# A decoder's last feed-forward in another order, without clips, and with its layer norm's root as a power on GpSimd

## What was changed

The reciprocal root of the last layer norm is an addition and a power of -0.5 on GpSimd; ScalarE's `last_rstd` and its explicit load of a table set (`exp_tables`) in this part are gone. The clips of rounded rows and rounded products on VectorE are gone: TensorE turns what ScalarE rounded. The addition to x signals by itself (`x1_read`), ahead of the statistics, and the turns wait for that. The rows of groups 2 and 3 are both turned in bank 7; the down products of tiles 0, 1 and of the later even tiles use bank 6, those of the later odd tiles bank 7. The order of the queues of ScalarE, TensorE and VectorE is another, and the row scales of groups 0 and 1 (`t_gsc`, `t_usc`) come ahead of a softmax division.

```diff
         def xt_bank(g):
-            return tiles2(g if g < 2 else 4 + g)
+            return tiles2(g if g < 2 else 7)
+
+        def down_at(t):
+            return ps[:, 6 if t < 2 else 6 + t % 2, 0:D]
...
         # GpSimd
+            for g in range(4):
+                r = rstd[:, 2 * g:2 * g + 2]
+                pool.wait_ge(sem("ln_var"), 4 * 5 + g + 1)
+                step.on(pool.tensor_tensor(r, mv[:, 2 * g:2 * g + 2, 1], eps_col.to_broadcast([128, 2]), ALU.add))
+                pool.wait_ge(step.sem, step.n)
+                pool.tensor_tensor(r, r, root_col.to_broadcast([128, 2]), ALU.pow).then_inc(sem("ln_rstd"), 1)
...
         # ScalarE
-                if (it, at) == (5, "end"):
-                    last_rstd(0)
-                    last_rstd(1)
...
             gated(3)
-            exp_tables()
-            last_rstd(2)
             rounded(1)
+            turned_products(0)
             rounded_rows(2)
-            last_rstd(3)
-            turned_products(0)
+            turned_rows(2)
+            turned_products(1)
             rounded(2)
-            turned_rows(2)
             gated(4)
-            turned_products(1)
+            turned_products(2)
             rounded_rows(3)
             rounded(3)
-            turned_products(2)
             gated(5)
             turned_rows(3)
-            rounded(4)
             turned_products(3)
-            for s in range(6, NT + 2):
-                if s < NT:
-                    gated(s)
-                if s <= NT:
-                    rounded(s - 1)
+            for s in range(6, NT):
+                rounded(s - 2)
+                gated(s)
                 turned_products(s - 2)
+            for t in (NT - 2, NT - 1):
+                rounded(t)
+                turned_products(t)
...
         # TensorE
             def turn_rows(g):
-                pe.wait_ge(sem("t_xc"), g + 1)
+                pe.wait_ge(sem("t_xr"), g + 1)
                 if g == 0:
-                    pe.wait_ge(sem("ln_var"), 4 * 5 + 2)
+                    pe.wait_ge(sem("x1_read"), 2)
                 if g == 2:
                     pe.wait_ge(sem("x1_free_act"), TURNS[1][("o", 7, 3)][2])
+                if g == 3:
+                    pe.wait_ge(sem("t_xT"), 3)
...
             def turn_products(t):
-                pe.wait_ge(sem("t_clip"), t + 1)
+                pe.wait_ge(sem("t_round"), t + 1)
                 if t >= 1:
                     pe.wait_ge(sem("t_hT"), t)
-                else:
-                    pe.wait_ge(sem("ln_var"), 4 * 5 + 4)
                 for k in range(HB):
+                    if t == 0 and k % 4 == 0:
+                        pe.wait_ge(sem("x1_read"), 3 + k // 4)
...
             def down(t):
                 pe.wait_ge(sem("t_hT"), t + 1)
                 if t == 0:
                     pe.wait_ge(sem("t_wq"), 12)
-                if t < 2:
-                    pe.wait_ge(sem("t_xT"), 3 + t)
+                if t == 0:
+                    pe.wait_ge(sem("x1_free_act"), TURNS[1][("o", 7, 3)][2])
+                elif t == 3:
+                    pe.wait_ge(sem("t_xT"), 4)
                 else:
-                    pe.wait_ge(sem("y_done"), t - 1)
+                    pe.wait_ge(sem("y_done"), t if t < 3 else t - 1)
...
             up(3)
             turn_products(0)
+            turn_products(1)
             turn_rows(2)
-            turn_products(1)
             gate(4)
             up(4)
             down(0)
+            turn_products(2)
             gate(5)
-            turn_products(2)
+            down(1)
+            up(5)
             turn_rows(3)
-            for s in range(5, NT + 3):
-                if s < NT:
-                    up(s)
-                if s + 1 < NT:
-                    gate(s + 1)
-                if s <= NT + 1:
-                    turn_products(s - 2)
-                if s == 5:
-                    down(1)
-                down(s - 3)
+            turn_products(3)
+            for s in range(6, NT):
+                gate(s)
+                down(s - 4)
+                up(s)
+                turn_products(s - 2)
+            down(4)
+            turn_products(6)
+            down(5)
+            down(6)
+            turn_products(7)
+            down(7)
...
         # VectorE
             def added_rows(g):
                 dve.wait_ge(sem("x1_out"), g + 1)
-                after(dve.tensor_tensor(x[:, 2 * g:2 * g + 2, :], tiles2(g), x[:, 2 * g:2 * g + 2, :], ALU.add))
+                dve.tensor_tensor(x[:, 2 * g:2 * g + 2, :], tiles2(g), x[:, 2 * g:2 * g + 2, :], ALU.add)\
+                    .then_inc(sem("x1_read"), 1)
+
+            def row_stats(g):
+                dve.wait_ge(sem("x1_read"), g + 1)
...
-            def clipped_rows(g):
+            def row_scales(g):
                 c = slice(2 * g, 2 * g + 2)
                 dve.tensor_scalar(t_gsc[:, c], t_xsc[:, c], ws[:, 0:1], None, ALU.mult)
                 dve.tensor_scalar(t_usc[:, c], t_xsc[:, c], ws[:, 1:2], None, ALU.mult).then_inc(sem("t_sc"), 1)
-                dve.wait_ge(sem("t_xr"), g + 1)
-                dve.tensor_scalar(t_xr[:, c, :], t_xr[:, c, :], MAGIC + 127.0, MAGIC - 128.0, ALU.min, ALU.max)\
-                    .then_inc(sem("t_xc"), 1)
...
-            def clipped(t):
-                dve.wait_ge(sem("t_round"), t + 1)
-                dve.tensor_scalar(t_r[t % 2], t_r[t % 2], MAGIC + 127.0, MAGIC - 128.0, ALU.min, ALU.max)\
-                    .then_inc(sem("t_clip"), 1)
...
                 if (it, at) == (6, "divide"):
                     scaled_rows(0)
                     scaled_rows(1)
-                if (it, at) == (6, "end"):
-                    clipped_rows(0)
-                    clipped_rows(1)
+                    row_scales(0)
+                    row_scales(1)
...
             product(0)
             product(1)
             added_rows(2)
-            clipped(0)
+            row_stats(2)
             product(2)
+            added_rows(3)
             scaled_rows(2)
-            added_rows(3)
-            clipped(1)
-            clipped_rows(2)
+            row_stats(3)
+            row_scales(2)
             product(3)
             scaled_rows(3)
-            clipped(2)
-            product(4)
-            clipped_rows(3)
-            clipped(3)
-            result(0)
-            for s in range(5, NT + 3):
-                if s < NT:
-                    product(s)
-                if s <= NT:
-                    clipped(s - 1)
-                if s == 5:
-                    result(1)
-                result(s - 3)
+            row_scales(3)
+            for s in range(4, NT):
+                result(s - 4)
+                product(s)
+            for t in range(NT - 4, NT):
+                result(t)
```

More of the change, by code:

```diff
@@ L233, in program @@
         t_xsc, t_xrs, t_hsc, t_hrs, t_gsc, t_usc, t_dsc = [small[:, 8 * i:8 * i + 8] for i in (3, 4, 6, 7, 8, 9, 10)]
-        magic_col, unmagic_col = small[:, 40:41], small[:, 41:42]
+        magic_col, unmagic_col, root_col = small[:, 40:41], small[:, 41:42], small[:, 42:43]
         def tiles2(a):
@@ L937, in _ @@
             ln_turned(4, 1)
[L939 to L943, removed]
             def rounded_rows(g):
@@ L1716, in down @@
                     pe.wait_ge(sem("t_wq"), 12)
-                if t < 2:
-                    pe.wait_ge(sem("t_xT"), 3 + t)
+                if t == 0:
+                    pe.wait_ge(sem("x1_free_act"), TURNS[1][("o", 7, 3)][2])
+                elif t == 3:
+                    pe.wait_ge(sem("t_xT"), 4)
                 else:
-                    pe.wait_ge(sem("y_done"), t - 1)
+                    pe.wait_ge(sem("y_done"), t if t < 3 else t - 1)
                 for k in range(HB):
-                    last = pe.matmul(ps[:, 6 + t % 2, 0:D], t_hqT[t % 2][:, k, :], t_down_q[:, k, :],
+                    last = pe.matmul(down_at(t), t_hqT[t % 2][:, k, :], t_down_q[:, k, :],
                                      start=(k == 0), stop=(k == HB - 1))
@@ L1822, in _ @@
                 dve.memset(head_rows[32 * a:32 * a + 1, a:a + 1], 1.0)
+            dve.memset(root_col, -0.5)
             dve.memset(magic_col, MAGIC)
@@ L2208, in product @@
                 after(dve.tensor_tensor(t_dsc[:, c], t_hsc[:, c], ws[:, 2:3], ALU.mult))
-            def clipped(t):
-                dve.wait_ge(sem("t_round"), t + 1)
-                dve.tensor_scalar(t_r[t % 2], t_r[t % 2], MAGIC + 127.0, MAGIC - 128.0, ALU.min, ALU.max)\
-                    .then_inc(sem("t_clip"), 1)
             def result(t):
                 dve.wait_ge(sem("t_dn"), t + 1)
-                dve.scalar_tensor_tensor(out=x[:, t, :], in0=ps[:, 6 + t % 2, 0:D], scalar=t_dsc[:, t:t + 1],
+                dve.scalar_tensor_tensor(out=x[:, t, :], in0=down_at(t), scalar=t_dsc[:, t:t + 1],
                                          in1=x[:, t, :], op0=ALU.mult, op1=ALU.add).then_inc(sem("y_done"), 1)
@@ L2222, in beside_x1 @@
                     added_rows(0)
```

(2 more changed lines are left out.)

## The program it belongs to

```python
def _layernorm(x, axis=-1, eps=1e-05):
    m = jnp.mean(x, axis=axis, keepdims=True)
    v = jnp.var(x, axis=axis, keepdims=True)
    return (x - m) / jnp.sqrt(v + eps)
...
    def _L1_ffn_ref(x, w_gate, w_up, w_down):       # 256 -> 1024 -> 256
        def _quant_weight(w):
            scale = jnp.mean(jnp.abs(w)) + EPS
            return (jnp.clip(jnp.round(w / scale), -1.0, 1.0), scale)

        def _quant_act(x):
            s = jnp.max(jnp.abs(x), axis=-1, keepdims=True) / 127.0 + EPS
            return (jnp.clip(jnp.round(x / s), -128.0, 127.0), s)

        def _qlinear(x, w):
            wq, ws = _quant_weight(w)
            xq, xs = _quant_act(x)
            return jnp.einsum('bsi,oi->bso', xq, wq) * xs * ws
        gate = jax.nn.silu(_qlinear(x, w_gate))
        up = _qlinear(x, w_up)
        return _qlinear(gate * up, w_down)
...
    x = x + _L1_xattn_ref(_layernorm(x, axis=-1), ctx_1024, mask_BxS2_bf1, ...)
    x = x + _L1_ffn_ref(_layernorm(x, axis=-1), ...)
```

## The kernel as it stood

| | |
|---|---|
| time, median of 3 runs | 896.95 us (894.42 to 902.69) |
| the profiled execution: its own time, its span | 898.39 us, 896.6 us |
| mean granted TensorE clock | 0.971 of full speed |
| busy share: TensorE, VectorE, ScalarE, GpSimd | 91%, 60%, 48%, 33% |
| the same in the last of 40 slices of the span (22.4 us each), in whole tenths | 70%, 60%, 50%, 0% |

### One profiled run, no edit

How to read it: one execution, slowest core, us unless ns; L and a number is a source line. 1 busy time by engine, 2 the same in 40 slices (tenths; PEclk the granted TensorE clock), 3 DMA queues, 4 the chain that set the end, 5 groups by cost and what they waited for, 6 DMA issues and landing times.

```text
span 896.6 us, 12518 instructions
## 1 busy us (share of the span) xinstructions
PE 812.5 (91%) x5087; PEld 499.5 (56%) x5092; DVE 541.1 (60%) x665; ACT 430.4 (48%) x647; POOL 295.6 (33%) x145
## 2 busy tenths in 40 slices
PE   8699798997989899999999999998999799989977
PEld 3244333342445466666666776666776566656745
DVE  4799799899994342233532452439774554574586
ACT  3775655655515654555545212224663222233475
POOL 0199889899960000000001010111019991000000
PEclk9899899998999999999999999999999999999999
DMA  9776857677984000000001031406000000000001
GB/s 294 204 209 187 224 150 189 177 198 191 259 217 152 37 1 1 2 0 1 1 1 54 1 112 54 182 19 259 3 3 1 1 1 1 1 1 1 1 7 42
DMA packets 26520, 77.02 MB, mean 86 GB/s; under 512 B 3584, under 2 KB 10496, under 8 KB 25344
## 3 DMA queue, kind: packets, MB, share of 16 engines
q1 hardware_dynamic: 25696, 74.13, 28.5%
q0 software_dynamic: 768, 2.10, 0.7%
HBM read 68.75 MB, written 7.08 MB: 85 GB/s over the span
## 4 chain that ended last, share of the span: by engine, by line
PE 61%; DVE 13%; ACT 11%; DMA 6%; issue 5%; POOL 3%; SPq 0%; DVEq 0%; POOLq 0%; ACTq 0%
PE ps L1318 11%; PE ps L1234 10%; PE ps L1120 5%; PE ps L1281 4%; PE ps L1415 4%; PE ps L1441 4%; PE ps L1306 3%; DMA region_b<-m_rows 3%; DVE region_c L1895 3%; PE ps L1057 3%; PE ps L1239 2%; DVE ps L1890 2%; POOL region_c L471 2%; PE ps L1484 2%; DMA region_c<-m_rows 2%
## 5 line engine op out<-in xcount | busy, mean ns | idle before, releaser
L1234 PE MATMUL ps<-xnT,region_a 128*128 128x512 f32 x256 | 120.2, 599 | 3.0 <-ACT region_c L719 2.3
L471 POOL TENSOR_TENSOR region_c<-region_c,region_b 128x1024 f32<-128x1024 f32 x42 | 100.0, 2387 | 51.4 <-DVE region_c L1895 49.3
L1120 PE MATMUL ps<-region_c,ident 128*128 128x512 f32 x168 | 88.2, 654 | 14.3 <-POOL region_c L471 7.3
L1895 DVE TENSOR_TENSOR_SCAN region_c<-region_c,ps 128x1024 f32<-128x1024 f32 x43 | 97.8, 2283 | 1.7 <-ACT ps L655 0.4
L490 POOL DMA_INDIRECT f_in<-xn,f_row x8 | 8.0, 994 | 267.1 <-DVE f_row L2006 265.2
L1318 PE MATMUL ps<-region_a,region_c 128*128 128x256 f32 x384 | 90.3, 381 | 0.0
L1318 PEld LDWEIGHTS ps<-region_a,region_c 128*128 128x128 f32 x384 | 72.3, 190 | 24.5 <-issue 16.3
L1234 PEld LDWEIGHTS ps<-xnT,region_a 128*128 128x128 f32 x256 | 47.2, 190 | 45.7 <-issue 35.9
L1972 DVE COPY region_b<-ps 128x512 f32<-128x512 f32 x32 | 21.5, 689 | 80.4 <-PE ps L1292 80.2
L1890 DVE TENSOR_TENSOR ps<-ps,region_c 128x1024 f32<-128x1024 f32 x52 | 63.1, 1214 | 10.4 <-PE ps L1093 10.3
L1120 PEld LDWEIGHTS ps<-region_c,ident 128*128 128x128 f32 x168 | 33.9, 207 | 51.5 <-issue 34.9
(11 more groups left out here) (252 smaller groups left out, 1566.3 us busy)
## 6 DMA issues: line engine op xcount, KB each, us to landing
region_b<-m_rows SPq DMA_DIRECT2D x43, 512.0 KB, 4.9
region_c<-m_rows SPq DMA_DIRECT2D x21, 512.0 KB, 4.8
xn<-m_brows SPq DMA_DIRECT2D x12, 512.0 KB, 5.4
region_a<-in_x_wo SPq DMA_DIRECT2D x2, 2048.0 KB, 11.2
m_rows<-region_b SPq DMA_DIRECT2D x4, 512.0 KB, 5.3
region_a<-in_x_wq SPq DMA_DIRECT2D x8, 256.0 KB, 7.2
region_b<-in_f_fc SPq DMA_DIRECT2D x1, 2048.0 KB, 8.1
region_b<-in_f_proj SPq DMA_DIRECT2D x1, 2048.0 KB, 12.5
```

Of the source, the lines that this page charges most:

```text
L471: pool.tensor_tensor(m_hc[u % 3], m_h[u % 3], m_cb[u % 3], ALU.mult).then_inc(sem("m_hc"), 1)
L1120: last = pe.matmul(ps[:, 4 + c, :], ident[:, :], m_hc[u % 3][:, c * HALF:c * HALF + HALF], start=(n == 0), stop=(n == DST - 1))
L1234: last = pe.matmul(b, w, xnT[:, k, cols(it)], start=(k == 0), stop=(k == KH - 1))
L1895: dve.tensor_tensor_scan(m_h[u % 3], m_da[u % 3].rearrange("p b t -> p (b t)"), inputs(u), 0.0, ALU.mult, ALU.add).then_inc(sem("m_scan"), 1)
```

## Expected

No engine is full in the last 45 us; each tile's loop through VectorE, ScalarE and TensorE and the queue order set the end. Terms 1.6 + 1.2 + 1.6 + 1.3 - 0.5 = 5.2 us gave 891.8 us, range 887.5 to 896.5.

## Timing with the edit

Run time went down by 0.53%.

| | before | after |
|---|---|---|
| median of 20 runs | 898.19 us (894.42 to 902.69) | 894.33 us (886.08 to 897.57) |
| profiled execution: time, span | 898.39 us, 896.6 us | 892.4 us, 890.6 us |
| mean granted TensorE clock of the span | 0.971 | 0.977 |

The ratio of after to before is 0.9947, with a 95% interval of 0.9929 to 0.9965: 0.53% faster, or 4.8 us of 898.19 (3.1 to 6.4). The two medians lie 3.9 us apart, the means of the 20 runs 4.7, and the spans of the two profiled executions 6.0 us.

A forecast was written before the change was run, and what follows sets the result against it.

The forecast's parts named there:

- The clips: Middle tiles of the last part: VectorE's 0.68 us clip per tile leaves the loop, partly becoming waits for ScalarE; 1.6 us gained.
- the row scales: Late attention: four pairs of 0.22 us, overlapping, move ahead of a softmax division TensorE waits on; 0.5 us lost.
- the drain: After the last of eight products starts: a 0.70 us clip queued behind it, and another following; 1.3 us gained with the order.
- The early read of the attention's result: Before the first product turn: reading the banks some 2 us sooner ends TensorE's 3.0 us idle; next product 1.6 us earlier.
- The table load: ScalarE in the last part: one of two 1.28 us loads lies on the chain, the other in slack; 1.2 us gained.
- the way to slower: Power on GpSimd takes, say, 10 us a group; VectorE stands still three times, about 908 us; slower by over 1%: 0.06.

## Afterwards

### Why the prediction was right, and where its sum was not

The forecast was 891.8 us from 896.95, a gain of 5.2 us with no change of over 1%; measured were 894.33 against 898.19, by the ratio 4.8 us (3.1 to 6.4), and 6.0 us between the two traces. It saw rightly that the loop of a tile and the order of the queues set the end, and that the gain would be small. Its sum met the measured time in part by luck: of its five terms only the smallest, the row scales, measured as forecast.

**The main cause.** The time came from taking the clips off VectorE in an order that can use it. With the clips put back alone into the changed kernel, the last part of the kernel (from the first product to the last result) took 50.13 us, as good as the 50.95 of the kernel before, and the whole time was the same as before (ratio 0.9999, 0.9974 to 1.0024); without them it takes 44.41. So with the clips 5.72 of the 6.54 us there are gone again: 3.45 by the start of the last product, 2.27 in the drain behind it. Neither half does as much alone. Taken out of the kernel before with nothing else changed, the clips were worth 2.71 us, of which 1.06 is clock (below); the new order with clips and root as before left the whole time the same (ratio 1.0008, 0.9982 to 1.0033). The reason is the loop of a tile: ScalarE rounds, VectorE clips, TensorE turns, ScalarE copies. With the clips back the last three products follow each other by 4.18 and 4.22 us, without them by 3.71 and 3.85.

**The early read of the attention's result, forecast 1.6 us: the step failed.** It said that TensorE's idle 3.0 us ahead of the first turn of products, spent waiting for statistics, would start the next product 1.6 us sooner. The new order, early read included, with clips and root left as they were, did start that turn 3.2 us sooner (14.46 instead of 17.63 us after the first product), but the fourth product only 0.06 and the fifth only 0.26 us sooner. The idle time was not what the fifth product waited for: it needs the third group of rows, whose clip had ended only 0.7 us before their turn began. By the last product this order was 1.77 us ahead; the drain with clips took that back, and the whole time was the same. Without clips, and with the root on ScalarE in both, the same order is worth 3.12 us (48.24 against 45.12, some of it clock), of which 0.38 had come by the fifth product. The early read was not run without the rest of the order.

**The table load, forecast 1.2 us: the step failed.** It took a load of 1.28 us to be worth its length since the chain of waits ran through it. With the power alone in the old order the last product began only 0.19 us sooner: ScalarE then waited 1.13 us in the same place for a gate product that had been made during the load. In the new order that product is done before, and the power is worth 0.71 us (45.12 us with the root back on ScalarE, 44.41 without). The Trainium skill (ScalarE: Activation LUTs, "What ACT_TABLE_LOAD costs") gives about 1283 ns for a load; the traces agree, at 1283 ns each. What the root on ScalarE, load and all, cost on the path was 0.19 us in the one order and 0.71 in the other.

**The clips, forecast 1.6 us over the middle tiles: right in kind, half in size.** With the clips put back into the changed kernel the last product starts 3.45 us later. In the old order, without them, it starts only 0.84 us sooner. The forecast read its term from the trace of the old order.

**The drain, forecast 1.3 us: the number came out by luck.** From before to after, the time from the last product to the end went from 11.05 to 9.72 us, which is 1.33. But in the profiled execution of the kernel before TensorE ran part of it at half its clock; in the same order at full clock it took 9.99 us, so the change itself is worth about 0.27 there. Without clips it takes 9.18 us in the old order, and in the new order 0.5 us more: there ScalarE copies the seventh tile before it rounds the eighth, and TensorE makes the seventh tile's down product before it turns the eighth. That this costs the 0.5 us is read from the traces; no run puts only these back, and it may be time that the change leaves lying.

**The sum.** The forecast added terms as if each stood by itself. But the parts hold one another: the changes of clips, order and root are worth 2.71, 0.83 and 1.25 us alone, 4.79 together, and 6.54 when made at once. Each of the three, and the 6.54, holds the same 1.06 us of clock in the drain of before; with that taken off (an estimate) they are 1.65, -0.23 and 0.19 alone, 1.6 together, and 5.5 at once. Made one after another, they give 1.65 (no clips), 3.12 (the order) and 0.71 (the root). Terms too large for the early read, the load and the drain and one too small for the clips gave a sum near the measured one.

**The row scales, forecast 0.5 us lost: right.** With only these put back behind the division, TensorE's turn of the probabilities came 0.54 us sooner. The forecast spoke of four pairs of instructions; two pairs move ahead of the division, those of groups 0 and 1.

**The power on GpSimd, the way to slower (10 us a group, about 908 us, whose working was not given): it did not come.** Its two instructions on 128x2 values took 0.19 and 0.69 us; the root of the third row group was ready 3.0 us before VectorE wanted it.

**What the forecast did not have: the clock.** In the kernel before, TensorE's granted clock was 0.50 (1.2 of 2.4 GHz) for 2.0 us behind that idle of 3.0 us, and the first turn took 1.94 us instead of 1.04; behind another idle of 2.2 us, in the drain, it fell to 0.50 again, and a down product took 1.71 us instead of 0.89. In the changed kernel no wait of TensorE in this part is over 1.5 us and the clock was 1.00 to the last result. The Trainium skill (TensorE: Matmul & The Clock Gate, Part 1) says that a gate halves the clock of an engine that has lately been idle; the trace agrees at these two waits. But a wait does not settle it: with the power alone the same 2.2 us of idle in the drain were followed by a clock of 1.00, and it took 1.06 us less; with the clips put back it was 1.00 behind 2.3 us. So about 1 us of the profiled difference depends on the execution, and without it the last part gained some 5.5 us and, with the row scales' loss, the whole some 5.0 us, near the 4.8 by many runs. How much the slow first turn adds is not settled.

### What to carry to other kernels

In a loop that hands a tile from engine to engine, a short instruction costs its length, two hand-overs and its place in a queue; removing one pays when the order lets the next engine take the tile at once. A stretch of the chain of waits is worth only what lies between it and the next longest path: before counting it, ask what its engine would wait for if it were gone (here 1.28 us of load hid 1.13 us of another wait). Terms read from one order of the work do not add up for another; put single parts back into the changed kernel, and not only into the old one. And before a microsecond between two traces is put down to a change, compare the granted clock of the stretch: here 1.06 us of the drain was clock, and it made a wrong term look right.

### What the runs showed of the hardware

- A power of -0.5 on GpSimd, 128x2 values in fp32, took 0.69 to 0.73 us; an addition of the same size took 0.19 to 0.22 us.
- The length of a wait does not settle TensorE's clock behind it. After the same wait of 2.8 us, the same 64 products of 128x64 took 2.09 us at a granted clock of 1.00 in the kernel before, and 3.52 us at 0.55 with the row scales put back, 3.63 at 0.53 with the power alone and 3.64 at 0.53 without clips.
- The changed kernel's 20 runs went from 886.08 us at a mean granted clock of 0.986 to 897.57 us at 0.970. Effects of one microsecond could be read only from a stretch of the trace.
